# Flamingo block on one core: routing weights spread by DMA into SBUF instead of by a matmul into PSUM

## The chip, the cores and the metric

The kernel runs on one core of a Trainium2 chip. A core has a matrix engine (TensorE, PE in the rows; its weight loads are PEld), a vector engine (VectorE, DVE), an activation engine (ScalarE, ACT), a general engine (GpSimd, POOL) and one that mainly issues transfers (SyncE, SP). Each engine works through its own list of instructions in order, and they wait for each other through semaphores. Two memories matter: SBUF, 128 partitions wide, and PSUM, eight banks of 128 x 512 fp32, into which matmuls write. The metric is device time in microseconds (us): 859.25 as the median of three executions (858.66 to 860.49).

## The reference

Sixty-four sequences of 64 tokens with 128 features go through four residual layers: a mixture of 8 experts routed by a context, a mixture of 32 experts routed in groups, an attention over 16 heads, and a feed-forward layer with ternary weights. The change lies in the second, whose core is:

```python
scores = jax.nn.sigmoid(h @ gate_w.T)                 # 32 experts a token
# ... top 4 of 8 groups, then top 8 experts, weights normalised and scaled by 2.5 -> combine[token, expert]
g = jax.nn.silu(jnp.einsum('th,eih->tei', h, w_gate)) # 64 hidden units an expert
u = jnp.einsum('th,eih->tei', h, w_up)
routed = jnp.einsum('tei,ehi->th', g * u * combine[:, :, None], w_down)
shared = silu(h @ sh_gate.T) * (h @ sh_up.T) @ sh_down.T
```

All 32 experts are computed for each token, and `combine` (zero for the experts not chosen) multiplies the hidden units.

## The kernel before

**Stages.** The first mixture (layer A) runs alone, up to some 211 us. Then the other three layers (B: the 32 experts, C: attention, D: feed-forward) run as a pipeline over eight chunks of 512 tokens: in iteration i (the loops at L728, L946, L1467, L1831) the engines work on B of chunk i, on C of chunk i-1, on the rest of C and the start of D of chunk i-2 and on the end of D of chunk i-3. Every engine's list is written out by hand; the table `S` (L440) says after which pair each step of another layer stands.

**A chunk of layer B.** It has 17 steps, called pairs, as two experts of 64 units fill 128 partitions: sixteen routed pairs, and one for the shared expert (pair 16). All matmuls are split into three of fp16 (high times high, high times low, low times high), since fp16 alone isn't exact enough. For pair e:

- PE, `gate_up` (L1661): three matmuls of 512 columns for g and three for u, into two of three PSUM banks that rotate (`GU`, L451).
- PE, `spread` (L1678): one matmul with the selector `sel` copies two rows of the weights `b_cT` onto 64 partitions each, into one PSUM bank, `SPREAD`. It waits until the product of the pair before has read that bank (`b_act_ready`).
- ACT, `silu` (L880): b_silu from g.
- DVE, `pair` (L1368): first product b_su = u * b_silu (L1374), second product b_act = SPREAD * b_su (L1378). The second waits for the spread and until POOL has read b_act of two pairs back (`b_al_ready`).
- ACT, `act_hi` (L887): b_ah, the fp16 high half of b_act. POOL, `low_part` (L631): b_al = b_act - b_ah, the low half (L636), one subtraction of 128 x 512.
- PE, `down` (L1686): twelve matmuls of 128 columns, three pairs behind.

**The weights.** During pairs 12 to 15 the routing of the next chunk is worked out on DVE (`route_groups`, `route_mask`, `route_top`, L1303 to L1360). PE transposes the result (`comb_T`, L1654), ACT takes the fp16 high half (`comb_hi`, L873), DVE the low half (`comb_lo`, L1362); both lie in `b_cT`, above each other.

**POOL** also subtracts low halves for the other layers (L699, L705, L710, L716), adds layer A's results to x (`combine`, L693), takes reciprocal roots (L625, L628) and issues gathers (L685), all in the same list. **SP** issues the context loads and output stores, one each a chunk.

Of the kernel before, what the change touches and what calls it, by code (L numbers as in the profile page):

```python
# [97 lines left out]
def build_flamingo(nc, x_d, ctxT_d, g_xattn_d, g_ffn_d, wg_d, bg_d, w1_d, b1_d, w2_d, b2_d,  # L98
# [12 lines left out]
    LAG = 3  # L111
    V9 = DK + 1

    with ExitStack() as ctx:
# [45 lines left out]
        sel = sb("sel", [P, PAIRS, 2, SEQ], F16)  # L160
# [111 lines left out]
        b_cT = sb("b_cT", [P, 2, CT], F16)  # L272
# [116 lines left out]
        y_slots = nc.dram_tensor("y_slots", (NTILE * ROWS, P), F32).ap()  # L389

# [34 lines left out]
        N_CONST = 13  # L425
# [7 lines left out]
        def xchunk(c):  # L433
# [11 lines left out]
                 route=12, score=12, groups=12, mask=13, top=13, comb_T=15, comb_hi=14, comb_lo=14, gather=8)  # L445
# [5 lines left out]
        GU, SPREAD = (ps4[:, 2, :], ps4[:, 0, :], ps4[:, 3, :]), ps4[:, 1, :]  # L451
# [11 lines left out]
        def g_bank(n):  # L463

            return GU[2 * (n % NP) % 3]

        def u_bank(n):

            return GU[(2 * (n % NP) + 1) % 3]
# [30 lines left out]
        def _(sp):  # L500
# [55 lines left out]

            load_ctx("C", 0)
            load_ctx("C", 1)
            for i in range(2, NC):
                load_ctx("C", i)  # L560
                store(i - 2)
            for c in (NC - 2, NC - 1):
                store(c)
# [4 lines left out]
        def _(pool):  # L568
            steps = [0]

            def step(ins):
# [28 lines left out]
            step(pool.memset(b_cT[2 * E32:P, :, :], 0.0))  # L600
# [12 lines left out]

            step(pool.memset(sel[:, :, :, :], 0.0))
            step(pool.affine_select(out=sel[:, :, :, :], in_=sel[:, :, :, :], compare_op=ALU.not_equal,
                                    fill=1.0 / WSCALE, base=0, pattern=[[-2, PAIRS], [-1, 2], [0, SEQ]],
                                    channel_multiplier=1))
            pool.affine_select(out=sel[:, :, :, :], in_=sel[:, :, :, :], compare_op=ALU.not_equal,
                               fill=1.0 / WSCALE, base=-E32, pattern=[[-2, PAIRS], [-1, 2], [0, SEQ]],
                               channel_multiplier=1).then_inc(const_ready, 1)  # L620
# [137 lines left out]
        def _(act):  # L758
# [185 lines left out]
            comb_hi(0)  # L944

            for i in range(NC + 3):  # L946
                B, C, D, E = i, i - 1, i - 2, i - 3
                for e in range(NP):
# [28 lines left out]
                    if has(B + 1):  # L977
# [8 lines left out]
                        if e == S["comb_hi"]:  # L986
                            comb_hi(B + 1)
# [17 lines left out]
        def _(dve):  # L1005
# [356 lines left out]
            def comb_lo(c):  # L1362
                dve.wait_ge(b_ch_ready, c + 1)
                at_least(dve, b_spread_ready, PAIRS * (c - 1))
                STT(out=b_cT[E32:2 * E32, c % 2, :], in0=m("comb_T")[0:E32, :], scalar=ROUTED_SCALE,
                    in1=b_cT[0:E32, c % 2, :], op0=ALU.mult, op1=ALU.subtract).then_inc(b_cl_ready, 1)

            def pair(c, e):  # L1368
# [96 lines left out]
            comb_lo(0)  # L1465

            for i in range(NC + 3):  # L1467
                B, C, D, E = i, i - 1, i - 2, i - 3
                chain.restart()
                for e in range(NP):  # L1470
# [27 lines left out]
                    if has(B + 1):  # L1498
# [11 lines left out]
                        if e == S["comb_lo"]:  # L1510
                            comb_lo(B + 1)
# [13 lines left out]
        def _(pe):  # L1525
# [135 lines left out]
            def gate_up(c, e):  # L1661
                n = NP * c + e
                x = (nB.hi[:, c % 2, :], nB.lo[:, c % 2, :])
                if e == 0:
# [3 lines left out]
                    if c >= 2:  # L1668
                        pe.wait_ge(c_pT_copied, BP * (c - 2) + 2)
# [8 lines left out]
            def spread(c, e):  # L1678

                if e == 0:  # L1680
                    pe.wait_ge(b_cl_ready, c + 1)
# [271 lines left out]
```

## Time and profile before

| | |
|---|---|
| median of three executions | 859.25 us (858.66 to 860.49) |
| the profiled execution, its span | 861.11 us, 859.4 us |
| mean granted clock of TensorE | 0.917 |
| busy share of the span | PE 78%, PEld 54%, DVE 71%, ACT 59%, POOL 53% |
| chain that ended last | PE 44%, DVE 27%, issue 9%, POOL 8%, ACT 7%, DMA 3% |

A row of work reads: line, engine, operation, output <- inputs, shapes. Tile names leave the buffer number out, so `ps` is any bank of ps4 or ps2 and `stage` any part of that buffer. "Idle before" an instruction is the time its engine stood still ahead of it, with what ended that wait. The chain is followed back from the last instruction; its shares say where time passes on the path, not what an edit would save. Time is counted from the span's start.

### The profile page before, as it was taken

How to read it: one execution, taken by the hardware profiler on the slowest of the kernel's cores; microseconds unless marked ns; L12 is line 12 of the kernel's file. 1: busy time of each engine (PE TensorE's matmuls, PEld its weight loads, DVE VectorE, ACT ScalarE, POOL GpSimd, SP SyncE). 2: the span in 40 equal slices, each digit the busy share in tenths (PEclk: the TensorE clock that was granted, in tenths of full speed). 3: DMA queues.
4: the chain of work that ended last, by engine and by line, in shares of the span. 5: the costliest groups of instructions: out<-in, count | busy, mean ns of one | idle time of the engine just before them, and what ended most of it. 6: DMA issues, size and time to landing. Idle time of an engine off the chain costs nothing.

```text
span 859.4 us, 20637 instructions
## 1 busy us (share of the span) xinstructions
PE 666.9 (78%) x7452; PEld 464.0 (54%) x7452; DVE 606.2 (71%) x1362; ACT 504.6 (59%) x913; POOL 456.6 (53%) x445
## 2 busy tenths in 40 slices
PE   6047988996079696897899689789789978998663
PEld 6045777775036354564566366466456645666352
DVE  4994887865167678779769778867976876775540
ACT  2645775663246383674686487387468647565533
POOL 6538875750648385277269339519726723633122
PEclk9999999999569999999899899899989989997675
DMA  9522562362100000000001001000000000000000
GB/s 305 178 60 60 158 179 73 79 73 57 31 19 17 10 14 22 5 14 23 5 2 41 12 1 29 20 5 27 22 5 2 26 1 2 25 3 5 10 13 13
DMA packets 32098, 35.34 MB, mean 41 GB/s; under 512 B 5152, under 2 KB 26144, under 8 KB 31232
## 3 DMA queue, kind: packets, MB, share of 16 engines
q1 hardware_dynamic: 27456, 24.71, 9.4%
q0 software_dynamic: 4544, 9.32, 4.9%
q8 instruction: 63, 1.03, 0.5%
q14 instruction: 35, 0.29, 0.1%
HBM read 24.70 MB, written 9.31 MB: 40 GB/s over the span
## 4 chain that ended last, share of the span: by engine, by line
PE 44%; DVE 27%; issue 9%; POOL 8%; ACT 7%; DMA 3%; SPq 0%; DVEq 0%; ACTq 0%; POOLq 0%
PE ps L1528 7%; PE ps L1529 6%; PE ps L1530 6%; DVE b_act L1378 3%; PE ps L1751 3%; DVE b_su L1374 3%; POOL b_al L636 3%; PE ps L1758 2%; PE ps L1684 2%; POOL stage L685 2%; DVE stage L1237 2%; PE ps_out L1528 2%; ACT w L912 2%; PE ps_misc L1778 2%; PE ps_out L1529 2%
## 5 line engine op out<-in xcount | busy, mean ns | idle before, releaser
L636 POOL TENSOR_TENSOR b_al<-b_act,b_ah 128x512 f16<-128x512 f32 x136 | 157.5, 1161 | 116.1 <-ACT b_ah L891 115.4
L884 ACT ACTIVATE b_silu<-ps 128x512 f32<-128x512 f32 x136 | 80.5, 592 | 68.2 <-PE ps L1530 67.4
L663 POOL DMA_INDIRECT a_rows<-x_rows,slot_token x78 | 94.0, 1205 | 46.7 <-issue 17.6
L1374 DVE TENSOR_TENSOR b_su<-ps,b_silu 128x512 f32<-128x512 f32 x128 | 88.0, 688 | 41.5 <-ACT b_silu L884 25.5
L891 ACT ACTIVATE b_ah<-b_act 128x512 f16<-128x512 f32 x136 | 85.1, 625 | 34.6 <-DVE b_act L1378 32.5
L1528 PE MATMUL ps_out<-wdn,b_ah 128*128 128x128 f16 x544 | 101.9, 224 | 2.8 <-POOL b_al L636 2.3
L1378 DVE TENSOR_TENSOR b_act<-ps,b_su 128x512 f32<-128x512 f32 x128 | 88.5, 692 | 19.0 <-POOL b_al L636 11.6
L1529 PE MATMUL ps_out<-wdn,b_ah 128*128 128x128 f16 x544 | 101.7, 224 | 0.0
L1530 PE MATMUL ps_out<-wdn,b_al 128*128 128x128 f16 x544 | 101.5, 223 | 0.0
L1684 PE MATMUL ps<-b_cT,sel 128*128 128x512 f16 x128 | 50.7, 396 | 53.6 <-DVE b_act L1378 52.1
L685 POOL DMA_INDIRECT stage<-y_slots,idx_u x64 | 61.6, 963 | 35.5 <-DMA y_slots<-a_y 23.5
L843 ACT ACTIVATE a_r<-ps,b1T 128x256 f32<-128x256 f32 x156 | 61.4, 476 | 20.9 <-PE ps L1530 17.1
L625 POOL TENSOR_TENSOR C_rstd<-C_var_eps,half_pow 128x4 f32<-128x4 f32 x8 | 8.3, 1035 | 112.6 <-DVE C_var_eps L1064 112.6
L1528 PEld LDWEIGHTS ps_out<-wdn,b_ah 128*128 128x128 f16 x544 | 54.6, 100 | 21.5 <-issue 6.6
L1529 PEld LDWEIGHTS ps_out<-wdn,b_ah 128*128 128x128 f16 x544 | 54.6, 100 | 15.1 <-issue 2.0
L1528 PE MATMUL ps<-w,stage 128*128 x312 | 55.4, 219 | 6.7 <-DVE stage L1237 5.2
L1528 PE MATMUL ps<-B_hi,wgu_u 128*128 128x512 f16 x136 | 54.4, 400 | 4.9 <-ACT w L917 3.3
L1530 PEld LDWEIGHTS ps_out<-wdn,b_al 128*128 128x128 f16 x544 | 54.6, 100 | 0.0
L1235 DVE CAST stage<-a_r 128x1024 f16<-128x1024 f32 x39 | 28.3, 726 | 37.3 <-ACT a_r L843 37.1
L1417 DVE TENSOR_REDUCE c_max<-ps 128x16 f32<-128x1024 f32 x32 | 39.1, 1222 | 21.9 <-PE ps L1751 21.9
L716 POOL TENSOR_TENSOR w<-w 128x512 f16<-128x512 f32 x32 | 36.3, 1157 | 34.0 <-ACT w L935 33.9
L1529 PE MATMUL ps<-B_lo,wgu_u 128*128 128x512 f16 x136 | 54.3, 399 | 0.0
(309 smaller groups left out, 2029.0 us busy)
## 6 DMA issues: line engine op xcount, KB each, us to landing
y_slots<-a_y SPq DMA_DIRECT2D x39, 128.0 KB, 1.9
stage<-a_w SPq DMA_DIRECT2D x2, 1024.0 KB, 11.2
x_rows<-a_rows SPq DMA_DIRECT2D x8, 256.0 KB, 2.3
cxC_f<-ctxT SPq DMA_DIRECT2D x8, 256.0 KB, 3.0
out<-a_r SPq DMA_DIRECT2D x8, 256.0 KB, 2.4
a_rows<-x_rows,slot_token POOLq DMA_INDIRECT x78
a_r<-ctxT SPq DMA_DIRECT2D x1, 1024.0 KB, 5.4
cbuf<-ctxT SPq DMA_DIRECT2D x1, 1024.0 KB, 9.7
```

Source lines behind the costliest of these rows:

```text
L636: pool.tensor_tensor(b_al[:, n % (LAG + 1), :], b_act[:, n % 2, :], b_ah[:, n % (LAG + 1), :], ALU.subtract).then_inc(b_al_ready, 1)
L663: pool.indirect_dma_start(a_rows[:, k % 4, h, :], None, x_rows, at)\
L685: pool.indirect_dma_start(a_yg[:, k, j, :], None, y_slots, at).then_inc(a_gathered, 16)
L843: act.activation(a_r[:, k % 2, f, :], h_bank(k, f), ACT.Relu, bias=b1T[:, bass.ds(expert * FC + f, 1)], scale=1.0 / WSCALE)\
L884: act.activation(b_silu[:, n % 2, :], g_bank(n), ACT.Silu, scale=1.0 / WSCALE)\
L891: act.activation(b_ah[:, n % (LAG + 1), :], b_act[:, n % 2, :], ACT.Copy).then_inc(b_ah_ready, 1)
L1374: TT(b_su[:, n % 2, :], u_bank(n), b_silu[:, n % 2, :], ALU.mult).then_inc(b_u_used, 1)
L1378: TT(b_act[:, n % 2, :], SPREAD, b_su[:, n % 2, :], ALU.mult).then_inc(b_act_ready, 1)
L1528: pe.matmul(out, w[0], x[0], start=start, stop=False, skip_group_check=shared)
L1529: pe.matmul(out, w[0], x[1], start=False, stop=False, skip_group_check=shared)
L1530: return pe.matmul(out, w[1], x[0], start=False, stop=stop, skip_group_check=shared)
L1684: pe.matmul(SPREAD, w, b_cT[:, c % 2, :], start=True, stop=True).then_inc(b_spread_ready, 1)
```

## The change

The selector and the spread matmul go, and with them the fp16 halves of the weights. `b_cT` now holds the transposed weights in fp32 (scaled on ACT). SP stores them to DRAM (`store_comb`), waits for that, and loads each expert's row back onto 64 partitions, two DMAs a pair, into a ring of four SBUF slots `b_sp` in the first half of `stage` (free after layer A). A slot is loaded again when the product of four pairs back has run. The second product reads the slot instead of a PSUM bank. The freed bank makes two full pairs of g/u banks, and PE's waits change with it. The three-way split of the down projection stays.

```diff
-        b_cT = sb("b_cT", [P, 2, CT], F16)
+        b_cT = sb("b_cT", [E32, CT], F32)
...
+        comb_rows = nc.dram_tensor("comb_rows", (2, E32, CT), F32).ap()
+        b_sp = stage[:, 0, :].rearrange("p (n t) -> p n t", n=RING)
...
-        GU, SPREAD = (ps4[:, 2, :], ps4[:, 0, :], ps4[:, 3, :]), ps4[:, 1, :]
+        GU = ps4[:, 2:4, :], ps4[:, 0:2, :]
...
+            def store_comb(c):
+                sp.wait_ge(b_cT_ready, c + 1)
+                sp.dma_start(comb_rows[c % 2, :, :], b_cT[:, :]).then_inc(comb_stored, 16)
+                sp.wait_ge(comb_stored, 16 * (c + 1))
+
+            def load_spread(c, e):
+
+                q = PAIRS * c + e
+                if q >= RING:
+                    before = q - RING
+                    sp.wait_ge(b_act_ready, NP * (before // PAIRS) + before % PAIRS + 1)
+                for half in range(2):
+                    row = comb_rows[c % 2, 2 * e + half, :].partition_broadcast(SEQ)
+                    sp.dma_start(b_sp[half * SEQ:(half + 1) * SEQ, q % RING, :], row)\
+                      .then_inc(b_sp_loaded[q % RING], 16)
...
+            store_comb(0)
+            for i in range(NC + 3):
+                B, E = i, i - 3
+                for e in range(PAIRS):
+                    if has(B):
+                        load_spread(B, e)
+                    if e == S["ctx_lo"] + 4 and 1 <= i < NC:
+                        load_ctx("C", i)
+                    if e == S["d_update"] + 4 and has(E):
+                        store(E)
+                if has(B + 1):
+                    store_comb(B + 1)
...
-            def comb_hi(c):
+            def comb_copy(c):
                 act.wait_ge(b_combT_ready, c + 1)
-                at_least(act, b_spread_ready, PAIRS * (c - 1))
-                at_least(act, b_cl_ready, c - 1)
-                act.activation(b_cT[0:E32, c % 2, :], m("comb_T")[0:E32, :], ACT.Copy, scale=ROUTED_SCALE)\
-                   .then_inc(b_ch_ready, 1)
+                at_least(act, comb_stored, 16 * c)
+                act.activation(b_cT[:, :], m("comb_T")[0:E32, :], ACT.Copy, scale=ROUTED_SCALE / WSCALE)\
+                   .then_inc(b_cT_ready, 1)
...
-                    dve.wait_ge(b_spread_ready, PAIRS * c + e + 1)
+                    q = PAIRS * c + e
+                    dve.wait_ge(b_sp_loaded[q % RING], 2 * 16 * (q // RING + 1))
                     at_least(dve, b_al_ready, n - 1)
-                    TT(b_act[:, n % 2, :], SPREAD, b_su[:, n % 2, :], ALU.mult).then_inc(b_act_ready, 1)
+                    TT(b_act[:, n % 2, :], b_sp[:, q % RING, :], b_su[:, n % 2, :], ALU.mult).then_inc(b_act_ready, 1)
...
-                else:
-                    at_least(pe, b_u_used, n - 1)
+                if e < 2 and c >= 2:
+                    pe.wait_ge(c_pT_copied, BP * (c - 2) + 2 + e)
+                if e >= 2:
+                    pe.wait_ge(b_silu_ready, n - 1)
                 split_mm(g_bank(n), wpart(wgu_g, e), x).then_inc(b_g_ready, 1)
-                at_least(pe, b_silu_ready, n)
-                if e == 0 and c >= 2:
-                    pe.wait_ge(c_pT_copied, BP * (c - 2) + 3)
+                if e >= 2:
+                    pe.wait_ge(b_u_used, n - 1)
                 split_mm(u_bank(n), wpart(wgu_u, e), x).then_inc(b_up_ready, 1)
...
-            def spread(c, e):
...
-                pe.matmul(SPREAD, w, b_cT[:, c % 2, :], start=True, stop=True).then_inc(b_spread_ready, 1)
...
                     if has(c + 2):
-                        pe.wait_ge(b_act_ready, NP * (c + 2) + PAIRS)
+                        pe.wait_ge(b_u_used, NP * (c + 2) + PAIRS)
```

`comb_lo` on DVE and the set-up of `sel` and of part of `b_cT` on POOL are left out as well.

PE's list at the end of a chunk, from pair 15's spread to pair 16's gate and up, before (L1684 is the spread, L1658 the transposes of the next chunk's weights, L1751 the scores of the attention, L1528 to L1530 gate and up):

```order
L1684 MATMUL ps<-b_cT,sel 128x512 [waits b_act_ready]
L1658 MATMUL ps_misc<-ident,b_comb 32x128 [waits b_comb_ready,b_score_ready]
L1658 MATMUL ps_misc<-ident,b_comb 32x128 x3
L1751 MATMUL ps<-cbuf,c_qh 64x256 [waits D_lo_ready,c_km_ready,c_k_ready,c_ql_ready,c_q_ready]
L1751 MATMUL ps<-cbuf,c_qh 64x256 x7
L1751 MATMUL ps<-cbuf,c_ql 64x256 x4
L1528 MATMUL ps<-B_hi,wgu_g 128x512 [waits b_u_used]
L1529 MATMUL ps<-B_lo,wgu_g 128x512
L1530 MATMUL ps<-B_hi,wgu_g 128x512
L1528 MATMUL ps<-B_hi,wgu_u 128x512 [waits b_silu_ready]
```

The same place after the change (the lines have moved; L1664 are the transposes, L1747 the scores, L1534 to L1536 gate and up):

```order
L1664 MATMUL ps_misc<-ident,b_comb 32x128 [waits b_comb_ready,b_score_ready]
L1664 MATMUL ps_misc<-ident,b_comb 32x128 x3
L1747 MATMUL ps<-cbuf,c_qh 64x256 [waits D_lo_ready,c_km_ready,c_k_ready,c_ql_ready,c_q_ready]
L1747 MATMUL ps<-cbuf,c_qh 64x256 x7
L1747 MATMUL ps<-cbuf,c_ql 64x256 x4
L1534 MATMUL ps<-B_hi,wgu_g 128x512 [waits b_silu_ready]
L1535 MATMUL ps<-B_lo,wgu_g 128x512
L1536 MATMUL ps<-B_hi,wgu_g 128x512
L1534 MATMUL ps<-B_hi,wgu_u 128x512 [waits b_u_used]
```

No spread and no wait for the product stands ahead of the transposes any more; gate now waits for silu and up for the first product, each of two pairs back.

DVE's list at the same place, from the end of the next chunk's routing to the shared pair, before (L1374 and L1378 are the two products, L1365 comb_lo, L1398 a key mask, L1381 the shared pair):

```order
L1359 TENSOR_TENSOR b_comb<-b_ws,b_wrec 128x128 [waits b_combT_ready,dve_chain]
L1374 TENSOR_TENSOR b_su<-ps,b_silu 128x512 [waits b_up_ready,b_silu_ready]
L1378 TENSOR_TENSOR b_act<-ps,b_su 128x512 [waits b_al_ready,b_spread_ready,b_u_used]
L1070 TENSOR_TENSOR D_lo<-ps,D_hi 128x512 [waits d_h_ready,D_hi_ready]
L1398 TENSOR_SCALAR cbuf<-c_khl,headmask 128x2x512
L1365 SCALAR_TENSOR_TENSOR b_cT<-ps_misc,b_cT 32x512 [waits b_spread_ready,b_ch_ready]
L1374 TENSOR_TENSOR b_su<-ps,b_silu 128x512 [waits b_up_ready,b_silu_ready]
L1378 TENSOR_TENSOR b_act<-ps,b_su 128x512 [waits b_al_ready,b_spread_ready,b_u_used]
L1381 SCALAR_TENSOR_TENSOR b_act<-ps,b_silu 128x512 [waits b_al_ready,b_up_ready,b_silu_ready]
```

And after (L1382 and L1387 are the products; `stage` is where the ring lies):

```order
L1373 TENSOR_TENSOR b_comb<-b_ws,b_wrec 128x128 [waits b_combT_ready,dve_chain]
L1382 TENSOR_TENSOR b_su<-ps,b_silu 128x512 [waits b_up_ready,b_silu_ready]
L1387 TENSOR_TENSOR b_act<-stage,b_su 128x512 [waits b_al_ready,b_sp_loaded2,b_u_used]
L1084 TENSOR_TENSOR D_lo<-ps,D_hi 128x512 [waits d_h_ready,D_hi_ready]
L1407 TENSOR_SCALAR cbuf<-c_khl,headmask 128x2x512
L1382 TENSOR_TENSOR b_su<-ps,b_silu 128x512 [waits b_up_ready,b_silu_ready]
L1387 TENSOR_TENSOR b_act<-stage,b_su 128x512 [waits b_al_ready,b_sp_loaded3,b_u_used]
L1390 SCALAR_TENSOR_TENSOR b_act<-ps,b_silu 128x512 [waits b_al_ready,b_up_ready,b_silu_ready]
```

comb_lo is gone from between the mask and pair 15, and the second product takes its weights from SBUF, released by a DMA's semaphore.

## Rows read from the trace of the kernel before

**Rows 1.** The page: its span, then costly groups (count | busy us, mean ns | idle before).

```profile
span 859.4 us, 20637 instructions
L636 POOL TENSOR_TENSOR b_al<-b_act,b_ah 128x512 f16<-128x512 f32 x136 | 157.5, 1161 | 116.1 <-ACT b_ah L891 115.4
...
L1378 DVE TENSOR_TENSOR b_act<-ps,b_su 128x512 f32<-128x512 f32 x128 | 88.5, 692 | 19.0 <-POOL b_al L636 11.6
...
L1684 PE MATMUL ps<-b_cT,sel 128*128 128x512 f16 x128 | 50.7, 396 | 53.6 <-DVE b_act L1378 52.1
```

**Rows 2.** Busy us by stretch: PE, PEld, DVE, ACT, POOL; clock; DMA share; GB/s.

```profile
505.20:556.20 51.00, 43.22 (x470) 27.84 (x471) 43.72 (x120) 31.82 (x64) 37.50 (x36) 0.96 0.07 21
556.20:576.90 20.70, 18.64 (x251) 12.38 (x249) 13.36 (x17) 15.84 (x20) 4.43 (x4) 0.93 0.02 5
719.20:763.90 44.70, 43.15 (x455) 27.27 (x456) 33.45 (x69) 27.74 (x51) 27.37 (x26) 0.96 0.05 14
```

**Rows 3.** Waits of PE in the same chunk.

```profile
PE ps L1684 <- DVE b_act L1378: 7.8, 5, 3.7
```

**Rows 4.** Waits of DVE in 505.2 to 576.9: us, times, longest.

```profile
DVE b_act L1378 <- POOL b_al L636: 2.0, 3, 1.5
...
DVE b_cT L1365 <- ACT b_cT L877: 1.2, 1, 1.2
```

**Rows 5.** Waits of POOL in the same chunk.

```profile
POOL B_rstd L625 <- DVE B_var_eps L1064: 0.6, 1, 0.6
```

**Rows 6.** Timeline (start us, us): two-SBUF-input DVE instructions beside POOL, and one alone.

```profile
527.59 0.75 DVE L1445 SCALAR_TENSOR_TENSOR x_sb<-a_r,tg,x_sb 128x512 f32<-128x512 f32 x1
527.66 1.70 POOL L710 TENSOR_TENSOR c_ql<-c_q,c_qh 128x512 f16<-128x512 f32 x1
...
543.15 1.61 DVE L1313 TENSOR_TENSOR b_mx<-b_scb 128x64 f32<-128x64 f32 x1
543.49 1.18 POOL L636 TENSOR_TENSOR b_al<-b_act,b_ah 128x512 f16<-128x512 f32 x1
...
685.39 0.23 DVE L1313 TENSOR_TENSOR b_mx<-b_scb 128x64 f32<-128x64 f32 x1
```

**Rows 7.** Timeline: second products of the chunk beside POOL rows: first, a middle one, last.

```profile
508.77 0.69 DVE L1378 TENSOR_TENSOR b_act<-ps,b_su 128x512 f32<-128x512 f32 x1
509.26 0.20 POOL L628 TENSOR_TENSOR C_offset<-C_neg_mean,C_rstd 128x4 f32<-128x4 f32 x1
...
518.34 2.29 POOL L636 TENSOR_TENSOR b_al<-b_act,b_ah 128x512 f16<-128x512 f32 x2
519.65 0.69 DVE L1378 TENSOR_TENSOR b_act<-ps,b_su 128x512 f32<-128x512 f32 x1 [1.47 <-POOL b_al L636]
...
556.49 1.16 POOL L636 TENSOR_TENSOR b_al<-b_act,b_ah 128x512 f16<-128x512 f32 x1 [6.25 <-ACT b_ah L891]
...
556.88 0.69 DVE L1378 TENSOR_TENSOR b_act<-ps,b_su 128x512 f32<-128x512 f32 x1
```

**Rows 8.** Timeline of the chunk's end: last key mask, scores, gate 16, shared pair.

```profile
553.79 0.48 DVE L1398 TENSOR_SCALAR cbuf<-c_khl,headmask 128x1024 f16<-128x1024 f16 x1
...
554.72 0.64 PE L1751 MATMUL ps<-cbuf,c_qh 32*64 32x256 f16 x8
...
555.51 0.61 PE L1528 MATMUL ps<-B_hi,wgu_g 128*128 128x512 f16 x1
...
558.34 0.69 DVE L1381 SCALAR_TENSOR_TENSOR b_act<-ps,b_silu 128x512 f32<-128x512 f32 x1 [0.77 <-PE ps L1530]
```

**Rows 9.** One line, layer A's subtraction from two SBUF inputs: ns min/median/max.

```profile
L1237 DVE TENSOR_TENSOR stage<-a_r,stage x39: 1224/1226/1256, 74.9 to 207.6; 128x1024 f16<-128x1024 f32 x39
```

**Rows 10.** DMA issues of the page: count, KB each, median us to landing.

```profile
y_slots<-a_y SPq DMA_DIRECT2D x39, 128.0 KB, 1.9
```

**Rows 11.** Timeline of the first chunk: the weights' copy and the first second product.

```profile
244.86 0.59 ACT L877 ACTIVATE b_cT<-ps_misc 32x512 f16<-32x512 f32 x1 [5.55 <-PE ps_misc L1658]
...
246.94 0.69 DVE L1378 TENSOR_TENSOR b_act<-ps,b_su 128x512 f32<-128x512 f32 x1
```

More of the change, by code:

```diff
@@ L111, in build_flamingo @@
     LAG = 3
+    RING = 4
     V9 = DK + 1
@@ L281, in build_flamingo @@
         b_combT_ready = sem("b_combT_ready")
-        b_ch_ready = sem("b_ch_ready")
-        b_cl_ready = sem("b_cl_ready")
+        b_cT_ready = sem("b_cT_ready")
+        comb_stored = sem("comb_stored")
+        b_sp_loaded = [sem(f"b_sp_loaded{n}") for n in range(RING)]
         b_g_ready = sem("b_g_ready")
         b_up_ready = sem("b_up_ready")
-        b_spread_ready = sem("b_spread_ready")
         b_silu_ready = sem("b_silu_ready")
@@ L424, in build_flamingo @@
         STATS = (0, 3), (3, NC)
-        N_CONST = 13
+        N_CONST = 12
         GX0, GF0, GX1, GF1 = 0, 2, 1, 3
@@ L444, in build_flamingo @@
                  D_lo=14, weigh=4, combine=5, norm_B=6, rstd_B=6, normalise_B=8, T_B=10, B_hi=10, B_lo=10,
-                 route=12, score=12, groups=12, mask=13, top=13, comb_T=15, comb_hi=14, comb_lo=14, gather=8)
+                 route=12, score=12, groups=12, mask=13, top=13, comb_T=15, comb_hi=14, gather=8)
         def has(c):
             return 0 <= c < NC
-        GU, SPREAD = (ps4[:, 2, :], ps4[:, 0, :], ps4[:, 3, :]), ps4[:, 1, :]
+        GU = ps4[:, 2:4, :], ps4[:, 0:2, :]
         SC = (ps2, ps4[:, 2:4, :], ps4[:, 0:2, :], ps2)
@@ L463, in g_bank @@
         def g_bank(n):
-            return GU[2 * (n % NP) % 3]
+            return GU[n % NP % 2][:, 0, :]
         def u_bank(n):
-            return GU[(2 * (n % NP) + 1) % 3]
+            return GU[n % NP % 2][:, 1, :]
         def head_pair(n):
@@ L555, in store @@
                 sp.dma_start(out_dram[:, bass.ds(c * JT, JT), :], x_out[:, :, :]).then_inc(stored, 16)
-            load_ctx("C", 0)
[L558 to L563, printed above, removed]
+            def store_comb(c):
[11 more added lines that the diff above has]
+                      .then_inc(b_sp_loaded[q % RING], 16)
+            load_ctx("C", 0)
+            store_comb(0)
[10 more added lines that the diff above has]
+                    store_comb(B + 1)
             sp.wait_ge(stored, 16 * NC)
@@ L943, in _ @@
             silu(0, 0)
-            comb_hi(0)
+            comb_copy(0)
             for i in range(NC + 3):
@@ L1360, in route_top @@
                     .then_inc(b_comb_ready, 1)
[L1362 to L1366, printed above, removed]
             def pair(c, e):
@@ L1464, in _ @@
             route_top(0)
-            comb_lo(0)
             for i in range(NC + 3):
@@ L1654, in comb_T @@
             def comb_T(c):
-                take(BANK["comb_T"], b_cl_ready, c + 1)
+                take(BANK["comb_T"], b_cT_ready, c + 1)
                 pe.wait_ge(b_comb_ready, c + 1)
@@ L1740, in scores @@
                         pe.wait_ge(d_g_ready, FC * (c - 1) + 3)
-                    elif has(c + 1):
-                        pe.wait_ge(b_act_ready, NP * (c + 1) + PAIRS)
                 else:
@@ L1840, in _ @@
                             down(B, e - LAG)
-                        if e < PAIRS:
-                            spread(B, e)
                     if has(D):
```

19 lines of the change are left out of this document (1 added, 18 removed).

## The prediction, made before the changed kernel ran

> **What bounds the kernel now.** I began with the page: VectorE (DVE) is busy 71% of the span and TensorE (PE) 78%, with no engine full, so a share of busy time decides nothing. The profiled execution took 861.1 us, 859.4 of it span [rows 1]; the median of the runs shown is 859.25, so 1.9 us come off the sum at the end.
>
> Next I cut the span into stretches by engine. The change touches only the eight chunks of the routed experts, 246 to 764 us. Four of them (chunks 3 to 6, counted from 0) run alike, and one stands here: 71.7 us, of which 51.0 us are the sixteen routed pairs and 20.7 the chunk's end [rows 2]. In the 51 us DVE works 43.7 and GpSimd (POOL) 37.5.
>
> Then the waits in one such chunk. PE waits 7.8 us for the second product before it may write the next spread [rows 3]. Over the kernel these spread waits come to 52.1 us, the largest number that the change removes [rows 1]. But nobody waits long for PE in return: of DVE's idle time, 2.0 us go to the low half that POOL computes and 1.2 us to the copy of the routing weights [rows 4]. So PE's stall is the effect of a full DVE, not a cause: PE stands and waits for b_act because DVE, in its order, is still in the routing of the next chunk. POOL has no spare time in the front half either: from 508 to 546 us it works through a queue, and its one wait for another engine above 0.2 us there is 0.6 us [rows 5].
>
> Last, the single rows of DVE and POOL side by side, since the second product will now read both inputs from SBUF. Until now it read one from PSUM. The trace has other DVE instructions with two SBUF inputs. One of them, 0.23 us long when POOL is silent, took 1.61 us when POOL's b_al came in: it ended 0.09 us after b_al, so it began about 0.14 us before b_al's end. The other way round, a POOL subtraction of the same shape as b_al (1.16 us mean [rows 1]) took 1.70 us because DVE's update of x_sb, with two SBUF inputs, had been admitted first: it stretched by 0.54 [rows 6]. These rows say that the two take turns, whichever is first, and the loser waits out the winner. The product as it is today shows nothing of that: its 128 executions last 0.69 us each [rows 1], though many lie on top of a POOL row [rows 7].
>
> The Trainium skill has this as a rule: its page "GPSIMD Engine Reference", section "8. Key points", says that POOL shares its SBUF interfaces with VectorE and contends with VectorE instructions that have two SBUF inputs. By that rule the old product lies outside the conflict and the new one inside, and rows 6 agree with it. The sum below stands on rows 6 and 7.
>
> **The change part by part.**
>
> *PE loses 128 spread matmuls and its wait on b_act.* In a full chunk PE's work was not what DVE waited for, so I count this at nothing in the pairs. It helps at the chunk's end: the transposes of the weights no longer stand behind the last spread. What is late next is the score product, which waits for DVE's last key mask at 553.79 + 0.48 = 554.27; from its start to that of gate/up 16 there are 0.79 us (554.72 to 555.51), so gate/up 16 can start near 555.1, and the shared pair at 558.34 comes about 0.4 us sooner [rows 8]. That is all I give to the removed comb_lo (0.68 us and its 1.2 us wait) too: the pair behind it only arrives earlier at the same wait for gate/up 16. Gain: 0.4 us a chunk.
>
> *The second product itself.* No row shows 128x512 fp32 from two SBUF inputs by a plain product. The nearest, 128x1024 from SBUF and SBUF, takes 1226 ns without a spread [rows 9], and 128x512 with one PSUM input 692 [rows 1]; half of 1226 is 613, so alone it costs 0.61 to 0.75 (the x_sb update with a third, pointer operand [rows 6]). I take 0.69, no change.
>
> *Taking turns with POOL.* I laid the sixteen products of the chunk from 505.2 us on POOL's rows, at their present times. Eleven touch a POOL operation; the first starts at 508.77 and would stretch POOL's C_offset, the last at 556.88 lies in b_al [rows 7]. Where POOL is first, the product waits until 0.14 us before that row ends; the five or six such waits add up to 2.4 us (the one at 519.65 falls into the second b_al of the pair that ends at 520.63: 0.84). Where the product is first, POOL waits: 3.1 us in sum. DVE and POOL wait for each other here (a product may not overwrite b_act before POOL has read it two pairs back), so both kinds lengthen one chain: 5.5 us. POOL's pause of 0.6 takes up some: 4.9. Less the 0.4 above: 4.5 us a chunk. Lower bound: every POOL delay falls into POOL's idle time in the routing, and DVE's holds into DVE's idle: zero, and 0.4 gained. Upper bound: each of the eleven waits out a whole b_al, 1.16 - 0.14 = 1.02, so 11 us a chunk.
>
> *Two DMAs a pair.* The ring has four slots; a load is released by the product four pairs back and has three pairs to arrive, 51.0 / 16 x 3 = 9.6 us on average [rows 2]. A 128 KB load lands in 1.9 us [rows 10], so the loads are hidden; even at double that, with two issues in turn, they are. If the cover were gone each pair would wait for a round trip of 4 us. SP's context loads and output stores now stand between these loads; their own releases come from work in the same pairs, so nothing queues behind a late one.
>
> *The first chunk.* There the way through DRAM is open: the weights' copy ends at 245.45, then a store of 64 KB and a load of 128 KB, 1.9 us each by the 128 KB row, and the issues put the first product at about 250 instead of 246.94 [rows 10, 11]. That is 3 us late; PE meanwhile fills both gate/up buffers, so the next pairs need not wait for it, and I let 2 of the 3 return: +1. For later chunks the weights are stored some 20 us before use [rows 2]: hidden.
>
> *The prologue.* POOL's set-up of the selector goes; what ends that stage is DVE waiting for x from DRAM. Nothing.
>
> **Sum.** Chunks 3 to 6: 4 x 4.5 = 18. Chunk 2 lacks the last layer's four POOL subtractions and chunk 1 two layers: 4 and 3. Chunk 7 has no routing for a next chunk and less POOL work (27.4 of 44.7 us [rows 2]): 3. Chunk 0: 1. Together +29: 861.1 + 29 = 890.1, less 1.9: 888 us. The bounds, from the median's 859, are 859 - 7 x 0.4 - 1 = 855 and 859 + 7 x 11 = 936.
>
> **The rivals.**
>
> *PE sets the pace (faster).* The spread wait is the largest wait on PE, 52.1 us, and the three gate/up banks were tied to it. If it mattered, the spreads' 50.7 us of PE time would be the most that can come back. The least is what DVE itself loses, comb_lo and its wait, 1.9 us in seven chunks: 13 us, so 859 - 13 = 846, and that I take. It decides from the point where DVE's holds fit into DVE's idle time. Against it: rows 4, where PE hardly appears. Chance 0.15.
>
> *POOL first at every meeting.* A product released by b_al's semaphore always finds the next b_al already begun, as at 519.65. If that is the rule, each of the eleven costs 1.02, and the sum is +60 to +75: 925. For it: POOL's queue is full. Against: many products today start in the gap before b_al. Chance 0.13.
>
> *The loads come late.* If 64 reads of one row, twice a pair, landed in over 8 us instead of 1.9, every pair would wait; each microsecond beyond the cover costs 128. From 1 us: 985. Rows 10 speak against it. Chance 0.04.
>
> *No conflict at this shape.* If the two engines did not take turns here, only the 0.4 a chunk and the first chunk's start remain: 857 to 859. Against it: rows 6, of the same element count. Chance 0.06.
>
> **How the numbers follow.** Forecast 0.62, the rivals 0.15, 0.13, 0.04, 0.06. What this kernel's measurement can tell from no change is about 0.2%, 1.7 us. Faster: the first rival and a third of the last, 0.17. Same: 0.04. Slower: 0.79. The forecast's own range is 872 to 908; for 8 in 10 I reach down to 860 and up to 918.
>
> **What would show it.** In the changed profile the second product's mean should rise from 692 ns to 0.85 to 1.1 us with a wide spread, ending just behind POOL rows; b_al's mean from 1161 ns to about 1.4; DVE's wait for b_al should grow; PE's idle time should move to waits for b_silu and b_u_used; the chunk should take about 76 us instead of 71.7, all of it inside the pairs, while 764 us to the end keeps its 95 us. A product that stays at 0.69 us, or DVE rows that wait for the weights' DMA beyond the first pair, would prove this wrong.

## The result: 3% slower

The changed kernel takes 886.8 us as the median of four executions (883.7 to 887.1), the kernel before 859.7: a ratio of 1.031, 95% interval 1.028 to 1.033. A second series later gave 885.6 us and 1.030 (1.025 to 1.034). The forecast was 888 us, range 860 to 918. The time came out within 2 us, and that is luck: two of its terms were wrong in opposite directions. They are taken apart below.

### The profile after

From the page of the changed kernel, first profile (span, then the chain that ended last, then costly groups as in [rows 1], then the loads as in [rows 10]):

```profile
span 885.1 us, 20620 instructions
...
DVE 31%; PE 26%; POOL 17%; issue 14%; ACT 7%; DMA 3%; SPq 0%; DVEq 0%; ACTq 0%; POOLq 0%
...
L651 POOL TENSOR_TENSOR b_al<-b_act,b_ah 128x512 f16<-128x512 f32 x136 | 166.8, 1231 | 111.4 <-ACT b_ah L905 109.4
L1387 DVE TENSOR_TENSOR b_act<-stage,b_su 128x512 f32<-128x512 f32 x128 | 133.9, 1046 | 27.9 <-POOL b_al L651 17.4
L905 ACT ACTIVATE b_ah<-b_act 128x512 f16<-128x512 f32 x136 | 85.6, 629 | 109.6 <-DVE b_act L1387 107.5
...
stage<-comb_rows SPq DMA_DIRECT2D x256, 128.0 KB, 2.9
```

The spread matmul's group, with its 50.7 us of work and 52.1 us of waits [rows 1], is gone, and with it PE's first place on the chain: 44% before, 26% now. DVE and POOL stand there instead, POOL with 17% where it had 8%. The second product (L1387 now) went from 692 to 1046 ns in the mean, 45 us of DVE more in all. b_ah, the first reader of the product, waits 107.5 us for it. The line of the product alone (minimum, median, maximum; then what DVE waited for ahead of it):

```profile
L1387 DVE TENSOR_TENSOR b_act<-stage,b_su x128: 691/748/2065, 250.7 to 782.2; 128x512 f32<-128x512 f32 x128
...
  POOL b_al L651: 17.4, 23
  DMA stage<-comb_rows: 6.9, 1
```

Left alone it still takes 0.69 us; 60 of the 128 take longer than 0.75. The loads were waited for once only, at the first pair.

The same steady chunk as in [rows 2], from its first product to the shared pair and on to the next chunk's first product (columns as there):

```profile
514.33:571.45 57.12, 42.88 (x464) 26.75 (x463) 50.84 (x120) 32.99 (x67) 42.77 (x39) 0.91 0.25 77
571.45:589.47 18.02, 15.92 (x246) 11.25 (x244) 12.01 (x15) 14.28 (x17) 2.27 (x2) 1.00 0.18 56
```

Cut at the same two marks (505.20, the shared pair at 558.34 [rows 8], 576.90), the kernel before has:

```profile
505.20:558.34 53.14, 45.36 (x477) 28.73 (x478) 45.06 (x121) 33.34 (x67) 39.20 (x38) 0.94 0.07 20
558.34:576.90 18.56, 16.50 (x246) 11.50 (x243) 12.02 (x15) 14.32 (x17) 2.73 (x3) 0.98 0.02 5
```

With one instruction fewer, DVE works 5.8 us longer in the pairs, POOL 3.6 longer, PE 2.5 us less. The pairs grow by 4.0 us, the chunk's end shrinks by 0.5.

How the turns are taken stands in the single rows (timeline of the changed kernel, start and length in us, the counterpart of [rows 7]):

```profile
519.76 1.15 POOL L714 TENSOR_TENSOR cxC_lo<-cxC_f,cxC_hi 128x512 f16<-128x512 f32 x1
520.24 1.22 DVE L1387 TENSOR_TENSOR b_act<-stage,b_su 128x512 f32<-128x512 f32 x1
520.87 1.60 POOL L651 TENSOR_TENSOR b_al<-b_act,b_ah 128x512 f16<-128x512 f32 x1
...
522.44 2.72 POOL L731 TENSOR_TENSOR w<-w 128x512 f16<-128x512 f32 x2
522.61 1.53 DVE L1387 TENSOR_TENSOR b_act<-stage,b_su 128x512 f32<-128x512 f32 x1 [0.23 <-POOL b_al L651]
```

The product that starts at 520.24 finds POOL's context subtraction running until 520.91 and ends at 521.46, which is 0.55 behind it: 0.69 less the 0.14 of start-up that [rows 6] showed. Now b_al, begun at 520.87, is the one that waits: it takes 1.60 instead of 1.16. The two subtractions L731 take 2.72 together, 2.29 before. In this chunk eight of the sixteen products were held, for 6.5 us in all (their lengths less 0.69), and POOL's rows were stretched by about 2.2 us. The Trainium skill, page "SBUF — State Buffer", section "SBUF: two separate sides", states it as a lock: of a VectorE operation with two SBUF inputs and a GpSimd operation that reads SBUF, the one that starts first keeps the shared pair of ports for the whole instruction and the other blocks entirely. The trace agrees that the loser waits out the winner: all 60 held products end 0.54 to 0.56 us behind the end of one of POOL's operations. For nine of the 60 the order of the starts does not fit the rule; they stand in the last section.

### The profile page after: what moved, and what is told of

Read it like the earlier page. It is cut to its first block, busy times and chain, and to the rows that moved or that the text cites. A ratio compares the mean times of both kernels' runs of the same rounds, so it can differ in the third digit from the quotient of the medians.

```text
span 885.1 us, 20620 instructions
## 1 busy us (share of the span) xinstructions
PE 647.6 (73%) x7324; PEld 452.4 (51%) x7324; DVE 642.2 (73%) x1354; ACT 502.4 (57%) x913; POOL 475.4 (54%) x441
## 4 chain that ended last, share of the span: by engine, by line
DVE 31%; PE 26%; POOL 17%; issue 14%; ACT 7%; DMA 3%; SPq 0%; DVEq 0%; ACTq 0%; POOLq 0%
POOL b_al L651 6%; PE ps L1534 4%; DVE b_su L1382 4%; PE ps L1535 3%; PE ps L1536 3%; DVE b_act L1387 3%; POOL w L731 3%; PE ps L1747 3%; PE ps L1754 2%; POOL stage L700 2%; ACT w L926 2%; DVE cbuf L1407 2%; DVE stage L1251 2%; ACT a_r L858 2%; DMA x_sb<-x 1%
## 5 line engine op out<-in xcount | busy, mean ns | idle before, releaser
L651 POOL TENSOR_TENSOR b_al<-b_act,b_ah 128x512 f16<-128x512 f32 x136 | 166.8, 1231 | 111.4 <-ACT b_ah L905 109.4
L1387 DVE TENSOR_TENSOR b_act<-stage,b_su 128x512 f32<-128x512 f32 x128 | 133.9, 1046 | 27.9 <-POOL b_al L651 17.4
L905 ACT ACTIVATE b_ah<-b_act 128x512 f16<-128x512 f32 x136 | 85.6, 629 | 109.6 <-DVE b_act L1387 107.5
L678 POOL DMA_INDIRECT a_rows<-x_rows,slot_token x78 | 98.3, 1260 | 42.0 <-issue 19.7
L1534 PE MATMUL ps_out<-wdn,b_ah 128*128 128x128 f16 x544 | 103.3, 226 | 21.5 <-POOL b_al L651 20.2
L1382 DVE TENSOR_TENSOR b_su<-ps,b_silu 128x512 f32<-128x512 f32 x128 | 87.5, 684 | 23.8 <-ACT b_silu L898 21.7
L1536 PE MATMUL ps_out<-wdn,b_al 128*128 128x128 f16 x544 | 103.5, 226 | 0.0
L1535 PE MATMUL ps_out<-wdn,b_ah 128*128 128x128 f16 x544 | 103.4, 226 | 0.0
L700 POOL DMA_INDIRECT stage<-y_slots,idx_u x64 | 66.1, 1034 | 35.3 <-DMA y_slots<-a_y 23.4
L1534 PEld LDWEIGHTS ps_out<-wdn,b_ah 128*128 128x128 f16 x544 | 55.2, 101 | 53.9 <-issue 27.7
L1534 PE MATMUL ps<-B_hi,wgu_u 128*128 128x512 f16 x136 | 54.7, 402 | 22.9 <-DVE b_su L1382 22.9
L731 POOL TENSOR_TENSOR w<-w 128x512 f16<-128x512 f32 x32 | 40.7, 1294 | 37.9 <-ACT w L949 37.9
L1534 PE MATMUL ps<-w,stage 128*128 x312 | 55.4, 219 | 6.4 <-DVE stage L1251 5.5
L1536 PEld LDWEIGHTS ps_out<-wdn,b_al 128*128 128x128 f16 x544 | 55.3, 102 | 0.0
L1536 PE MATMUL ps<-B_hi,wgu_u 128*128 128x512 f16 x136 | 54.4, 400 | 0.0
L1536 PE MATMUL ps<-w,stage 128*128 x312 | 54.3, 219 | 0.0
```

What stands on the lines that cost most here:

```text
L651: pool.tensor_tensor(b_al[:, n % (LAG + 1), :], b_act[:, n % 2, :], b_ah[:, n % (LAG + 1), :], ALU.subtract).then_inc(b_al_ready, 1)
L678: pool.indirect_dma_start(a_rows[:, k % 4, h, :], None, x_rows, at)\
L700: pool.indirect_dma_start(a_yg[:, k, j, :], None, y_slots, at).then_inc(a_gathered, 16)
L731: pool.tensor_tensor(d_gl[:, k, :], d_g[:, k, :], d_gh[:, k, :], ALU.subtract).then_inc(d_gl_ready, 1)
L905: act.activation(b_ah[:, n % (LAG + 1), :], b_act[:, n % 2, :], ACT.Copy).then_inc(b_ah_ready, 1)
L1387: TT(b_act[:, n % 2, :], b_sp[:, q % RING, :], b_su[:, n % 2, :], ALU.mult).then_inc(b_act_ready, 1)
```

## The experiments

Three theories stood against each other: the turn-taking (A), the loads (B), and PE's new order and banks (C). Up to the last shared pair a kernel's work is that of the chunks; behind it comes the tail, in which the change alters nothing. Both are given, since they have different causes:

| kernel | median, us | last shared pair at | span less that |
|---|---|---|---|
| before (two profiles) | 859.7 | 763.9, 762.3 | 95.5, 95.4 |
| changed (four profiles) | 886.8 | 784.5, 784.7, 786.0, 787.2 | 100.6, 100.6, 95.0, 95.0 |
| before, factor from SBUF | 886.9 | 791.7 | 95.8 |
| before, 120 spreads left out | 851.0 | 753.5 | 95.2 |
| changed, no loads | 880.7 | 783.4 | 95.3 |
| changed, silu in PSUM | 854.8 | 758.6 | 95.3 |
| the same, u first | 857.8 | 761.0 | 94.6 |
| before, b_al of 64 columns | 838.4 | 738.9 | 99.5 |
| changed, b_al of 64 columns | 822.6 | 721.3 | 94.1 |

### One operand of the kernel before

```diff
+        b_sp = stage[:, 0, 0:CT]
...
-                    TT(b_act[:, n % 2, :], SPREAD, b_su[:, n % 2, :], ALU.mult).then_inc(b_act_ready, 1)
+                    TT(b_act[:, n % 2, :], b_sp, b_su[:, n % 2, :], ALU.mult).then_inc(b_act_ready, 1)
...
+            chain(dve.memset(b_sp, 0.25 / WSCALE))
```

> The kernel before with one operand changed: the second product reads its routing factor from a constant in SBUF (filled once, 512 columns) instead of from the PSUM bank of the spread. The 128 spread matmuls run as before and are waited for as before; there are no loads of weights. The output is not the reference's, since the weights are replaced by a constant. Theory A (taking turns between POOL and a DVE instruction with two SBUF inputs costs the time): the whole loss of the pairs comes back without any DMA and without PE's new order; a steady chunk's pairs grow by about 4.3 us as in the changed kernel, nothing is gained at the chunk's end, so about 885 to 895 us, with the second product's mean near 1.05 us and b_al's near 1.23 us. Theory B (the loads, their issue on SyncE and their traffic cost the time): 859 us, product 0.69 us. Theory C (PE's new order and its four banks cost the time): 859 us.

886.9 us, ratio to the kernel before 1.032 (1.027 to 1.037). From its page:

```profile
L637 POOL TENSOR_TENSOR b_al<-b_act,b_ah 128x512 f16<-128x512 f32 x136 | 166.3, 1227 | 115.7 <-ACT b_ah L892 115.0
L1379 DVE TENSOR_TENSOR b_act<-stage,b_su 128x512 f32<-128x512 f32 x128 | 135.3, 1057 | 17.9 <-POOL b_al L637 11.6
```

Changing where one operand lies, apart from a constant that is written into that place once before the chunks, gives the product and b_al of the changed kernel almost to the digit. A steady chunk's pairs grow by 4.3 us, as expected, and the way to the last shared pair by 27.8 us (29.4 against the second profile of before). Theory A holds; B and C, which wanted 859 us here, fall as causes of the loss.

### What PE's spreads are worth

```diff
-                    dve.wait_ge(b_spread_ready, PAIRS * c + e + 1)
+                    dve.wait_ge(b_spread_ready, c + 1)
...
-                        if e < PAIRS:
+                        if e == 0:
                             spread(B, e)
```

> The kernel before with 120 of its 128 spread matmuls left out: one spread a chunk stays, and all sixteen products of the chunk read that PSUM bank, so the weights of pairs 1 to 15 are wrong. Everything else (comb_lo, three gate/up banks, the copy in two halves) stays. It isolates what PE's spreads and the 52.1 us of waits in front of them are worth. Theory A, with DVE as the bound of the pairs: nothing in the pairs and up to 0.4 us a chunk at its end, 855 to 860 us. Rival (PE sets the pace): up to the 50.7 us of the spreads come back; 846 us or less.

851.0 us, ratio 0.991 (0.988 to 0.994): between the two expectations, which both missed it. The chunks say where it comes from. The steady ones still take 71.7 us (its stretch from the first product to the shared pair, then to the next chunk):

```profile
500.80:553.60 52.80, 43.48 (x462) 27.32 (x463) 45.11 (x121) 33.26 (x67) 39.66 (x39) 0.92 0.07 21
553.60:572.50 18.90, 16.84 (x247) 11.65 (x245) 12.05 (x15) 14.23 (x17) 2.17 (x2) 0.96 0.01 2
```

So there PE's wait of 7.8 us [rows 3] was worth 0.1 us at most. But chunks 0, 1 and 2 shrank by 1.9, 1.3 and 0.9 us, chunk 6 by 2.1, and chunk 7 from its first product to its shared pair from 44.8 to 40.8. Those have less work for the other layers on DVE and POOL, and there the spread mattered: 8.8 to 10.4 us up to the last shared pair, by which of the two profiles of before one takes.

### What the loads cost

```diff
-                    if has(B):
-                        load_spread(B, e)
...
-                    dve.wait_ge(b_sp_loaded[q % RING], 2 * 16 * (q // RING + 1))
...
-                    TT(b_act[:, n % 2, :], b_sp[:, q % RING, :], b_su[:, n % 2, :], ALU.mult).then_inc(b_act_ready, 1)
+                    TT(b_act[:, n % 2, :], b_sp[:, 0, :], b_su[:, n % 2, :], ALU.mult).then_inc(b_act_ready, 1)
```

> The changed kernel without its DMAs for the weights: no store of the weights, none of the 256 loads, no waits for them; the second product reads one constant slot of the ring in SBUF, so the weights are a constant. Theory A (taking turns): what goes is the way through DRAM at the first chunk, 6.9 us of waiting there, of which some 3 to 4 us reach the end; all else stays, 880 to 885 us, product mean about 1.05 us. Theory B (the loads cost the time): back to 855 to 860 us with a product of 0.69 us. Theory C (PE's order): 880 to 885 us as theory A, so this run only parts A and C from B.

880.7 us, ratio 1.025 (1.020 to 1.030). The product's group:

```profile
L1380 DVE TENSOR_TENSOR b_act<-stage,b_su 128x512 f32<-128x512 f32 x128 | 132.6, 1036 | 23.7 <-POOL b_al L646 20.1
```

1036 ns without any load, 1046 with 256 of them: the loads have no part in it, and theory B falls a second time. Of the 6.1 us between the medians, the profiles show 1.1 to 3.8 up to the last shared pair (783.4 against 784.5 to 787.2), 2.6 to 3.8 against the two that have the same tail of 95 us; the rest is the tail, below. What the loads cost lies at the start: the first shared pair stands at 290.5 without them and at 293.5 to 295.2 in the four profiles with them.

### The product with a PSUM operand again, loads kept

ACT writes silu back into the gate's bank; DVE takes u (PSUM) by the weights (SBUF) first, then silu (PSUM) by that result (SBUF).

```diff
-                act.activation(b_silu[:, n % 2, :], g_bank(n), ACT.Silu, scale=1.0 / WSCALE)\
+                act.activation(g_bank(n) if e < PAIRS else b_silu[:, n % 2, :], g_bank(n), ACT.Silu, scale=1.0 / WSCALE)\
...
-                    TT(b_su[:, n % 2, :], u_bank(n), b_silu[:, n % 2, :], ALU.mult).then_inc(b_u_used, 1)
+                    TT(b_su[:, n % 2, :], u_bank(n), b_sp[:, q % RING, :], ALU.mult).then_inc(b_u_used, 1)
...
-                    TT(b_act[:, n % 2, :], b_sp[:, q % RING, :], b_su[:, n % 2, :], ALU.mult).then_inc(b_act_ready, 1)
+                    TT(b_act[:, n % 2, :], g_bank(n), b_su[:, n % 2, :], ALU.mult).then_inc(b_act_ready, 1)
...
-                    pe.wait_ge(b_silu_ready, n - 1)
+                    pe.wait_ge(b_act_ready, n - 1)
```

> The changed kernel with its loads, but with one PSUM operand in each of the two products again: ACT writes silu back into the gate's PSUM bank, the first product is u (PSUM) by the loaded weights (SBUF), the second silu (PSUM) by the first product (SBUF). PE's wait before the next gate in a bank moves from silu to the second product. Nothing is left out. Theory A (taking turns): no product meets POOL any more, both at about 0.69 us, b_al back at about 1.16 us; the pairs of a steady chunk fall back to 51 us or a little less and the 0.9 us gained at the chunk's end stays, so 848 to 858 us, faster than both kernels. Theory B (loads): about 886 us as the changed kernel. Theory C (PE's order of the change, which stays and gets one more wait on the product): 885 us or more.

854.8 us over ten executions, ratio 0.996 (0.993 to 0.998): faster than both kernels, with nothing left out. From its page:

```profile
L651 POOL TENSOR_TENSOR b_al<-b_act,b_ah 128x512 f16<-128x512 f32 x136 | 157.3, 1160 | 116.0 <-ACT b_ah L905 114.5
L1387 DVE TENSOR_TENSOR b_act<-ps,b_su 128x512 f32<-128x512 f32 x128 | 88.6, 692 | 40.2 <-ACT ps L898 16.5
L1383 DVE TENSOR_TENSOR b_su<-ps,stage 128x512 f32<-128x512 f32 x128 | 87.7, 685 | 16.4 <-PE ps L1537 8.3
```

Both products are at 0.69 us and b_al at 1.16 again, although all 256 loads run. The steady chunk takes 71.6 us, so the 0.9 us that was expected at its end did not come. What is won lies, as with the spreads, outside the steady chunks: from shared pair to shared pair 0.8 us in chunk 1, 1.6 in chunk 2 and 4.3 in chunk 7, while chunk 0, with its way through DRAM, loses 2.5.

The same with PE's two groups of a pair in the other order:

```diff
-                split_mm(g_bank(n), wpart(wgu_g, e), x).then_inc(b_g_ready, 1)
...
                 split_mm(u_bank(n), wpart(wgu_u, e), x).then_inc(b_up_ready, 1)
+                if e >= 2:
+                    pe.wait_ge(b_act_ready, n - 1)
+                split_mm(g_bank(n), wpart(wgu_g, e), x).then_inc(b_g_ready, 1)
```

> The version with silu in PSUM and one PSUM operand in each product, with PE's two matmul groups of a pair in the other order: first u, whose bank is free after the first product, then the gate, whose bank is free only after the second. Nothing is left out. If PE's wait for the second product ahead of the gate costs time, some of it comes back: 848 to 853 us against 854.8. If DVE and POOL bound the pairs, no change: 854 to 856 us. Against it: silu then begins after the pair's last matmul, and the second product waits for it; if that wait ends last, 856 to 862 us.

857.8 us, 0.998 (0.996 to 1.000) of the kernel before in its own series. It is no gain over the gate first; the two intervals overlap, so that it is worse isn't shown. Its page bears out the objection: the second product's wait for silu grew.

```profile
L1387 DVE TENSOR_TENSOR b_act<-ps,b_su 128x512 f32<-128x512 f32 x128 | 88.5, 692 | 44.9 <-ACT ps L898 26.2
```

### POOL's side of the conflict

In both kernels b_al cut to 64 of its 512 columns from the fifth pair on (the line of the changed one; in the kernel before the same line is L636):

```diff
-                pool.tensor_tensor(b_al[:, n % (LAG + 1), :], b_act[:, n % 2, :], b_ah[:, n % (LAG + 1), :],
+                pool.tensor_tensor(b_al[:, n % (LAG + 1), 0:(CT if n <= LAG else 64)], b_act[:, n % 2, 0:(CT if n <= LAG else 64)], b_ah[:, n % (LAG + 1), 0:(CT if n <= LAG else 64)],
```

> The changed kernel with POOL's b_al cut from 512 to 64 columns from the fifth pair on, so that 448 columns of the low half stay as they were and the output is not the reference's. It takes away most of what the second product can meet on POOL; loads, PE's order and the product's operands stay. To be read against the same cut in the kernel before. Theory A (taking turns): the products fall from a mean of 1.05 us to about 0.75 us, what is left being other POOL rows, and the loss against the cut kernel before shrinks from 27 us to between -5 and +8 us. Theories B and C (loads, PE's order): the loss against the cut kernel before stays at some 25 us.

> The kernel before with the same cut of POOL's b_al to 64 columns from the fifth pair on: the control for the run above. POOL loses some 130 times 0.9 us of work in the pairs. If POOL's queue holds the pairs today, the steady chunk falls below 71.7 us by a few us, 835 to 855 us; if DVE alone does, 857 to 860 us.

822.6 us (817 to 829) and 838.4 us (835 to 840). With a short b_al the same change is 15.8 us faster instead of 27 slower (17.6 up to the last shared pair). The product, from the page of the changed kernel with the cut:

```profile
L1387 DVE TENSOR_TENSOR b_act<-stage,b_su 128x512 f32<-128x512 f32 x128 | 97.8, 764 | 11.8 <-DMA stage<-comb_rows 6.9
```

764 ns, near the expected 0.75; the gain was larger than theory A allowed (-5 to +8 was expected). The mechanism stands, the size was missed: with POOL out of the way the rest of the change is worth more than the 8 us of the experiment on the spreads, and now in the steady chunks too: 2.4 us in the pairs (first product to shared pair, the kernel before with the cut, then the changed one), 1.4 to 2.4 us of the whole chunk:

```profile
559.40:609.50 50.10, 44.56 (x477) 28.47 (x478) 42.04 (x121) 33.27 (x67) 26.30 (x39) 0.97 0.08 21
```

```profile
549.10:596.80 47.70, 41.66 (x462) 27.00 (x460) 41.80 (x120) 33.01 (x67) 30.69 (x39) 0.92 0.34 95
```

Whether these are the spreads or the fourth bank wasn't parted. The control answers its own question: 53.1 us fell to 50.1, and the whole chunk from 71.7 to 68.4, so POOL's work does hold the pairs.

### The tail

> The changed kernel once more, unaltered, for a second profile. Its first profile has two parts of loss: about 20.6 us up to the last shared pair, and 5 us more in the 100.6 us behind it, where the granted clock in 20 us of the tail stood at 0.59 against 0.76 before; the four experiments so far have 95.2 to 95.8 us there. If the tail's loss belongs to the change, this profile has 100 us behind the last shared pair again, and the time is 886 to 887 us. If it comes and goes from execution to execution, the tail is 95 us in some and the times spread between about 881 and 887 us; the steady chunk keeps 75.1 us in either case.

> The changed kernel unaltered, a third profile, for the tail. Of its eight timed executions five have a mean granted clock of 0.902 to 0.906 and take 886.7 to 887.6 us, three have 0.914 to 0.920 and take 882.3 to 884.1 us; both profiles so far are of the first kind, with 100.6 us behind the last shared pair. If the tail's 5 us go with the granted clock there, a profile of the second kind has some 95 to 97 us behind the last shared pair, with about 784.5 us up to it as in the others. If the difference sits elsewhere, it has 100 us again and the gain before.

> The same once more, since which kind of execution a profile catches cannot be chosen: 882 to 888 us, with 784.5 us up to the last shared pair in either kind, and 95 to 101 us behind it.

> The kernel before unaltered, a second profile. Its timed executions lie between 854.5 and 861.5 us; the first profile, of 861.1 us, has 763.9 us up to the last shared pair and 95.5 us behind it. If its spread too comes from the granted clock of a stretch, a faster execution has the steady chunk at 71.7 us and differs in the start, the last chunk or the tail alone.

The second profile has 100.6 us behind the last shared pair, as the first. The third and fourth have 95.0. The third 20 us behind that pair, in the first profile of the changed kernel, in its third, and in the kernel before (same columns as [rows 2]):

```profile
824.49:844.49 20.00, 17.36 (x192) 11.05 (x192) 10.70 (x12) 9.47 (x12) 0.00 (x0) 0.59 0.00 1
```

```profile
826.03:846.03 20.00, 15.38 (x232) 9.71 (x232) 10.76 (x13) 13.20 (x16) 1.12 (x1) 0.84 0.01 2
```

```profile
803.93:823.93 20.00, 16.32 (x216) 10.82 (x218) 10.65 (x12) 13.44 (x15) 1.70 (x2) 0.76 0.01 2
```

At a granted clock of 0.59, 192 matmuls take 17.36 us; at 0.84, 232 take 15.38. Of the two levels, 1.2 and 2.4 GHz, the first of these stretches ran mostly at the lower and the second mostly at the upper; in the 20 us ahead PE had been busy for 11.22 us in the one and 11.37 in the other, at a granted clock of 0.67 in both. In all thirteen profiles the two go together: 0.59 in this stretch where the tail takes 99.5 to 100.6 us, 0.67 to 0.84 where it takes 94.0 to 95.8. So these 5.6 us come and go with the clock in a stretch that the change doesn't touch, and the cut kernel before had them too (99.5). The two profiles with the short tail came 1.3 to 2.7 us later to the last shared pair, with 75.2 to 75.8 us in chunks 3 to 5 instead of 75.1, which was not expected; so an execution of that kind is only about 3 to 4 us faster as a whole. What decides which kind an execution becomes stays open. Five of the changed kernel's eight timed executions took 886.7 to 887.6 us, like the two profiles with the long tail, and none of the kernel before took more than 861.5; whether the change makes the long tail more frequent isn't shown. The second profile of the kernel before (859.4 us) has the steady chunk at 71.7 us again and a tail of 95.4; it is 1.3 us ahead of the first by the end of chunk 1. No profile caught one of its 855-us executions, so what makes those isn't shown.

## Why the prediction was right, and where it was not

**The bound and the sign.** That PE's 52.1 us of waits were an effect and not a cause held in the steady chunks, which is where the forecast put most of its sum: the experiment without spreads left their 71.7 us as they were. The rival "PE sets the pace" (846 us) is refuted there, though not in the short chunks. That a full DVE was the cause is only half of it: with b_al short the same chunk took 68.4 us, so POOL held it too. [Rows 4] also left out DVE's longest wait in that chunk, 6.9 us for silu; it was no price of the spreads, since in the pairs 3.7 of its 3.9 us stayed without them.

**PE's share was mis-sized.** The step "nothing in the pairs, 0.4 us a chunk at its end" gave 2.8 us in seven chunks. The spreads alone were worth 8.8 to 10.4, nearly all inside the pairs of chunks 0 to 2, 6 and 7. The step argued from one chunk in the steady state and carried it to chunks whose DVE and POOL have less to do. The row against it was there: in chunk 7 PE worked 43.15 of 44.70 us [rows 2]. There DVE did wait for PE (the kernel before, from chunk 7's first product to its shared pair: us, times, longest), and without spreads that wait fell to 1.5:

```profile
DVE b_su L1374 <- PE ps L1530: 5.4, 7, 1.9
```

At the chunk's end the step was right: 18.56 to 18.02, so 0.5.

**The turn-taking.** The mechanism was right and, with one operand changed in the kernel before, shown. Its terms were not: from eleven meetings a chunk I had 2.4 us of DVE's holds and 3.1 of POOL's delays; measured were 6.5 and 2.2. DVE loses more often than the laid-over rows said, as the rival "POOL first at every meeting" feared for all of them, but less of it reaches the end. I let 4.9 of 5.5 us lengthen the pairs; of 8.7 only 4.0 did (4.3 with the one operand changed). A count too small and a share too large nearly cancelled. The rival's 925 us was wrong in this, not in the count of holds alone.

**The chunks.** Forecast and measured growth up to the last shared pair, first profiles: chunk 0 with the open way through DRAM 1 and 2.0; chunk 1, 3 and 2.4; chunk 2, 4 and 1.4; chunks 3 to 5, 4.5 each and 3.4 each; chunk 6, 4.5 and 3.1; chunk 7, 3 and 1.4. Together 29 and 20.6. By the experiments that is +27.8 to +29.4 for the turns, -8.8 to -10.4 for PE, +1.1 to +3.8 for the loads, each measured on another kernel; that they add up so in the changed one isn't shown. The forecast had about +31, -2.8 and +1, so the term for PE is the one that was off. (Its lower bound of 855 takes off a further 1 us that nothing in its text gives; the first chunk adds 1.)

**The loads.** Hidden, as said: DVE waited for them once, 6.9 us, and the first second product stood at 250.73, where "about 250" was forecast. A load lands in 2.9 us, not in the 1.9 that the row of another transfer gave [rows 10]; the cover of 9.6 us swallowed that.

**The tail.** "Keeps its 95 us" missed in the first profile by 5.1 us and held in two of four. 8.4 us too many in the chunks and 5.1 too few behind them is why the total was so near: two errors that cancel, by luck.

**The signs looked for.** The product's mean (0.85 to 1.1 forecast, 1.05), DVE's longer wait for b_al (11.6 to 17.4 us) and the chunk (about 76 forecast, 75.1) came. b_al's mean did not reach 1.4: 1.23. Of the waits forecast for PE one came, 22.9 us for `b_u_used`; a wait for `b_silu` does not show. PE's idle time went as much to two places that the forecast did not name: the transposes' wait for the routing (4.2 us before) and the down projection's wait for b_al (2.3 before).

```profile
PE ps_misc L1664 <- DVE b_comb L1373: 28.6, 8, 4.0
...
PE ps L1534 <- DVE b_su L1382: 22.9, 14, 3.2
PE ps_out L1534 <- POOL b_al L651: 20.2, 25, 1.7
```

## What to carry to other kernels

Before an operand is moved from PSUM to SBUF to spare another engine, look at what GpSimd is doing at that time: here an instruction of unchanged 0.69 us became 1.05 in the mean, and the sign of the whole change hung on the length of GpSimd's subtraction beside it. Of two products in a row, let each take one operand from PSUM if the factors can be regrouped; that turned 27 us of loss into 4 of gain. And price a wait in every kind of chunk, not in the steady one alone: the one that is worth nothing there can be the bound where the other engines have less to do.

## What was not expected of the hardware

Nine of the 128 products were held for more than 1.2 us, longer than one GpSimd subtraction. All nine started while GpSimd issued a gather and lost to the b_al right behind it (timeline of the changed kernel):

```profile
545.79 1.03 POOL L700 DMA_INDIRECT stage<-y_slots,idx_u  x1 [0.17 <-issue]
546.51 2.06 DVE L1387 TENSOR_TENSOR b_act<-stage,b_su 128x512 f32<-128x512 f32 x1
546.85 1.17 POOL L651 TENSOR_TENSOR b_al<-b_act,b_ah 128x512 f16<-128x512 f32 x1
...
548.18 1.23 POOL L700 DMA_INDIRECT stage<-y_slots,idx_u  x1 [0.16 <-issue]
549.21 0.69 DVE L1387 TENSOR_TENSOR b_act<-stage,b_su 128x512 f32<-128x512 f32 x1
549.42 1.50 POOL L651 TENSOR_TENSOR b_al<-b_act,b_ah 128x512 f16<-128x512 f32 x1
```

The product of 546.51 starts 0.34 us before b_al and still waits it out; the one of 549.21, beside the next gather, starts 0.21 before and goes first. By the rule quoted above, first come first served, the first of the two should have won, and by its row it did not. The trace of the kernel before had such a case already, the first row of [rows 6]: DVE's L1313 at 543.15 starts 0.34 us before b_al and waits it out, and it too starts beside a gather:

```profile
542.52 0.96 POOL L685 DMA_INDIRECT stage<-y_slots,idx_u  x1 [0.16 <-issue]
```

So that row shows that DVE waits, but not, as the prediction read it, that whichever is first goes first. GpSimd's spans are rough, and no run here took the gathers away, so whether the issue itself held the product stays open.

ScalarE's silu costs the same into PSUM as into SBUF: 583 and 590 ns in the mean, from the pages of the two kernels.

```profile
L898 ACT ACTIVATE ps<-ps 128x512 f32<-128x512 f32 x128 | 74.6, 583 | 40.8 <-PE ps L1537 39.7 <-issue 0.5
```

```profile
L898 ACT ACTIVATE b_silu<-ps 128x512 f32<-128x512 f32 x136 | 80.3, 590 | 42.1 <-PE ps L1536 41.6
```
